# Sums of an MLP opened by the residual, one value projection moved into the stage before, one quantisation spread over three engines

## The chip, the cores and the metric

The kernel runs on one core of a Trainium2 chip. A core has TensorE (PE: matmuls and transposes into PSUM), VectorE (DVE), ScalarE (ACT), GpSimd (POOL), and SyncE (SP), which here issues the DMAs. The engines run side by side and wait for each other through semaphores. The metric is the device time of one execution in microseconds (us), the median of several runs. PE's clock has two levels, 1.2 and 2.4 GHz; the profile gives the granted clock as a share of 2.4 GHz.

## The reference, cut to what matters

Batch 1, 512 tokens, width 512, all float32. Three blocks are added to a residual x in turn.

```python
x = x + xattn(layernorm(x), ctx, masks)      # self-attention, cross-attention, MLP, each with residual and layer norm
x = x + attn(layernorm(x))                   # 16 heads of 32, causal
x = x + ffn(layernorm(x))                    # grouped-query attention (8 query, 2 key/value heads of 128), then 8 experts

# the end of xattn
ff = relu(x @ ffn_w1 + ffn_b1) @ ffn_w2 + ffn_b2        # 512 -> 2048 -> 512
x  = layer_norm(x + ff, ln3_g, ln3_b)

# attn, no biases
q = x @ Wq.T;  k, v = split(x @ Wkv.T)

# ffn: keys and values are quantised in groups of 128 (one head of one token) to 16 levels
def qgroup(w):
    scales = clip(max(w) - min(w), 1e-5) / 15
    base   = clip(round(-min(w) / scales), 0, 15)
    return (clip(round(w / scales) + base, 0, 15) - base) * scales
k = rope(qgroup(xn @ qgroup(w_k).T));  v = qgroup(xn @ qgroup(w_v).T)
q = rope(xn @ qgroup(w_q).T)
```

## The kernel before

One program, a row of stages, each a block in which every engine has an instruction list of its own; a stage begins when the engines have finished the one before. The order on each engine is the order of the code, and semaphores (`then_inc`, `wait_ge`) tie the lists together. The 512 tokens are four tiles of 128 rows (`TT` = 4). The stages in order: start, self-attention (`sa`), cross-attention (`ca`), MLP (`phase_mlp`), the third attention (`attn`, `phase_attention`), the projections of grouped-query attention (`phase_qkv`), that attention, the experts. The edit touches MLP, `attn` and `phase_qkv`.

**MLP.** 16 iterations n over slices of 128 hidden units. Operands are split into a rounded part and a rest (`hi`, `lo`), and three matmuls of a faster type make one product. In `phase_mlp`, iteration n runs the first layer of slice n (12 matmuls, L1002 to L1004, into `psH`) and the second layer of slice n-1 (12 matmuls, L1013), which adds into four PSUM sums `acc`, one per token tile, over the whole loop. PE opens the sums with four float32 matmuls of a zero tile (L984; POOL's memset L964 makes it) and closes them with four more (L1017). A float32 matmul shows as two passes in the profile. ACT copies the weights (L1030), takes the relu (L1055, L1056); DVE makes the weights' rests (L1077); POOL makes the hidden units' rest (L975). Beside this the loop quantises 16 pieces of weights for later stages: DVE extremes and scales (L835 to L848), ACT scales (L854), DVE rounds (L860), POOL turns back (L866), PE transposes (L992), ACT copies out (L1036). DVE's list also adds the bias `b2` to the residual `a` and a shift to `x`, a tile in each of the first four iterations (L1096, L1097).

After the loop DVE waits for `closed`, and works in two halves of two tiles: residual plus `acc` (L1103), statistics (L157, L160), ACT's square root (L196) with four small DVE steps behind it, gain (L1108), addition to x (L1112), statistics again, ACT's root again, normalisation (L186). PE transposes each normalised tile (L213), ACT copies it to `aT` (L220).

**`attn`.** PE projects q and k of the first four heads (L612, L629) from `aT`, ACT and DVE split them (L692, L700, L746), PE projects the values of all four tiles (L651, 16 matmuls), DVE copies them to `v_all` (L781). The loop's first scores (L381) wait for `v_copied` of all four.

**`phase_qkv`.** PE projects 12 groups of 512 columns (L1202): first keys and values of the four tiles, which ACT copies to `kv` (L1220), then q, two groups a tile (L1223). DVE quantises all of `kv` in one go, `quantise` (L1126 to L1140, on 2048 columns each), then rotates k of four tiles and q of four tiles (`rotate`, L1233 to L1237). Then ten heads, the two of k first: PE transposes (L1212) into one of two PSUM banks, ACT copies the rounded part (L1226), DVE makes the rest (L1255), and PE may use a bank again when DVE is through with it.

## Time and profile before

| | |
|---|---|
| median of three runs | 1521.7 us (1515.76 to 1526.73) |
| the profiled execution | 1520.1 us, its span 1518.3 us |
| PE busy | 1327.3 us (87%) |
| PE weight loads | 940.7 us (62%) |
| DVE busy | 1161.3 us (76%) |
| ACT busy | 1051.6 us (69%) |
| POOL busy | 836.7 us (55%) |
| chain that ended last | PE 38%, DVE 8%, issue 5%, POOL 3%, ACT 1% |
| mean granted clock of PE | 0.946 |

Of the span, MLP takes about 267.5 to 407.4 us, `attn` 407.4 to 551, `phase_qkv` 551 to 619, and the experts most of what is behind. A share of busy time is an average over stages; what an edit in a stage is worth is read from the timeline of that stage: who ends last before the next stage can begin.

In the rows below, a timeline row is: start in us, duration in us, engine, line, operation, output<-inputs, shapes, how many instructions are merged, and in brackets how long the engine had been idle and what ended that. PEld is a weight load, SPq a DMA issue.

### The profile page before, as it was taken

Reading aid. Unit: us, or ns where it says so; the run is one execution under the profiler, and the core shown is the slowest. Engines: PE = TensorE matmul, PEld = TensorE weight load, DVE = VectorE, ACT = ScalarE, POOL = GpSimd, SP = SyncE. Lnnn points to the kernel's source line nnn. Section 1 sums busy time; section 2 is a strip of 40 time slices with the busy share of each in tenths; the row PEclk is TensorE's granted clock in tenths of the full one; section 3 lists DMA queues with packets and bytes.
Section 4 is the critical chain, followed back from the end, with each engine's and each line's share of the span. In section 5 each row is a group of like instructions: output and inputs, shape, how many; then the busy total and the mean of one; then the engine's idle time right before and its main releaser. Section 6 shows DMA issues by size and latency. Waiting matters only on the chain.

```text
span 1518.3 us, 26295 instructions
## 1 busy us (share of the span) xinstructions
PE 1327.3 (87%) x7544; PEld 940.7 (62%) x7544; DVE 1161.3 (76%) x2424; ACT 1051.6 (69%) x2601; POOL 836.7 (55%) x1715
## 2 busy tenths in 40 slices
PE   7998788799489877896599999999999999999992
PEld 3565354577245533764477777777777777777771
DVE  3686366788544539758999999999999999999722
ACT  1674465577144521646599999999999999999920
POOL 1355245366022300225877778887878887787822
PEclk9999899899698989798699999999999999999996
DMA  9120530542100000221533333333333333333114
GB/s 325 30 85 2 188 111 26 151 134 92 35 21 15 2 8 0 84 84 59 204 108 122 125 108 124 125 126 114 118 124 125 123 114 118 126 126 113 34 52 135
DMA packets 61299, 148.73 MB, mean 98 GB/s; under 512 B 7152, under 2 KB 30192, under 8 KB 61040
## 3 DMA queue, kind: packets, MB, share of 16 engines
q1 hardware_dynamic: 59888, 142.93, 28.2%
q0 software_dynamic: 1280, 4.20, 0.9%
q8 instruction: 65, 1.06, 0.3%
q14 instruction: 66, 0.54, 0.1%
HBM read 136.10 MB, written 11.01 MB: 97 GB/s over the span
## 4 chain that ended last, share of the span: by engine, by line
PE 38%; DVE 8%; issue 5%; POOL 3%; ACT 1%; DMA 0%; POOLq 0%; DVEq 0%
PE moe_psH L1779 19%; PE moe_psY L1798 9%; DVE scales L1164 4%; PE moe_psT L1766 4%; PE moe_psV L1766 2%; PE moe_psU L1787 1%; PE moe_psY L1813 1%; POOL moe_tile L866 1%; DVE moe_tile L860 1%; POOL wT L866 1%; POOL sorted_in L1738 1%; ACT wT L854 1%; PE moe_psY L1758 0%; POOL moe_weights L1746 0%; DVE wT L860 0%
## 5 line engine op out<-in xcount | busy, mean ns | idle before, releaser
L866 POOL TENSOR_SCALAR moe_tile<-moe_tile,scales 128x128 f32<-128x128 f32 x672 | 294.8, 453 | 79.5 <-DVE moe_tile L860 79.5
L866 POOL TENSOR_SCALAR wT<-wT,scales 128x128 f32<-128x128 f32 x672 | 300.8, 461 | 63.2 <-DVE wT L860 63.1
L854 ACT ACTIVATE wT<-wT,scales 128x128 f32<-128x128 f32 x616 | 251.4, 489 | 14.7 <-DVE scales L1510 14.4
L854 ACT ACTIVATE moe_tile<-moe_tile,scales 128x128 f32<-128x128 f32 x616 | 251.5, 485 | 10.1 <-DVE scales L1510 9.6
L1779 PE MATMUL moe_psH<-moe_weights,wT 128*128 x840 | 218.2, 382 | 1.9 <-issue 1.9
L1779 PE MATMUL moe_psH<-moe_weights,moe_later 128*128 x840 | 215.6, 379 | 0.0
L1798 PE MATMUL moe_psY<-moe_weights,a 128*128 x420 | 198.9, 593 | 3.1 <-DVE moe_later L1548 3.1
L1164 DVE TENSOR_REDUCE scales<-wT 128x12 f32<-128x1536 f32 x112 | 195.2, 1743 | 0.0
L1164 DVE TENSOR_REDUCE scales<-moe_tile 128x12 f32<-128x1536 f32 x112 | 195.0, 1741 | 0.0
L1779 PEld LDWEIGHTS moe_psH<-moe_weights,moe_later 128*128 128x128 f32 x840 | 159.6, 190 | 21.7
L1779 PEld LDWEIGHTS moe_psH<-moe_weights,wT 128*128 128x128 f32 x840 | 150.7, 190 | 20.3 <-issue 3.0
L1641 ACT ACTIVATE moe_weights<-moe_psT 128x1024 f32<-128x1024 f32 x112 | 112.8, 1007 | 19.4 <-PE moe_psT L1766 19.4
L1798 PEld LDWEIGHTS moe_psY<-moe_weights,a 128*128 128x128 f32 x420 | 71.4, 190 | 51.6 <-issue 51.4
L450 POOL TENSOR_SCALAR sa_shifted<-sa_shifted,sa_row_inv 128x512 f32<-128x512 f32 x64 | 47.3, 757 | 78.0 <-DVE sa_row_inv L442 78.0
L450 POOL TENSOR_SCALAR attn_shifted<-attn_shifted,attn_row_inv 128x128 f32<-128x128 f32 (+3 forms) x64 | 32.8, 532 | 103.1 <-DVE attn_row_inv L442 103.1
L450 POOL TENSOR_SCALAR gqa_shifted<-gqa_shifted,gqa_row_inv 128x128 f32<-128x128 f32 (+3 forms) x32 | 16.4, 532 | 125.5 <-DVE gqa_row_inv L442 125.5
L1766 PEld LDWEIGHTS moe_psT<-ident,wT 128*128 128x128 f32 x448 | 54.3, 146 | 45.0 <-issue 28.9
L1548 DVE TENSOR_TENSOR oT_all<-oT_all,moe_psY 128x1024 f32<-128x1024 f32 x52 | 63.2, 1216 | 17.7 <-PE moe_psY L1798 17.6
L1766 PE MATMUL moe_psT<-ident,wT 128*128 128x128 f32 x448 | 60.9, 281 | 16.6 <-POOL wT L866 15.5
L1766 PEld LDWEIGHTS moe_psT<-ident,moe_tile 128*128 128x128 f32 x448 | 52.3, 141 | 31.8 <-issue 27.4
L1648 ACT ACTIVATE moe_weights<-moe_psV 128x512 f32<-128x512 f32 x112 | 66.4, 593 | 3.5
L1548 DVE TENSOR_TENSOR moe_later<-moe_later,moe_psY 128x1024 f32<-128x1024 f32 (+1 forms) x52 | 56.3, 1082 | 16.3 <-PE moe_psY L1798 15.1
(414 smaller groups left out, 2764.0 us busy)
## 6 DMA issues: line engine op xcount, KB each, us to landing
wT<-w_moe_dram SPq DMA_DIRECT2D x56, 768.0 KB, 4.3
moe_tile<-w_moe_dram SPq DMA_DIRECT2D x56, 768.0 KB, 4.3
wT<-enc_dram SPq DMA_DIRECT2D x16, 512.0 KB, 7.1
mlp_raw<-w_mlp_dram SPq DMA_DIRECT2D x32, 256.0 KB, 3.5
blocks<-w_attn_dram SPq DMA_DIRECT2D x16, 320.0 KB, 2.9
sorted_in<-causal SPq DMA_DIRECT2D x1, 3840.0 KB, 21.4
wT<-key_mask_dram SPq DMA_DIRECT2D x1, 2048.0 KB, 12.8
w_v<-ca_wkv_dram SPq DMA_DIRECT2D x4, 512.0 KB, 3.5
```

What stands on the lines that cost most here:

```text
L450: pool.tensor_scalar(p, p, self.row_inv[:, u:u + 1], 1.0, ALU.mult, ALU.mult).then_inc(self.probs_ready, 1)
L854: ins = act.activation(out[:, b, :], w[:, b, :], ACT.Relu, bias=s[:, BASE, b:b + 1], scale=s[:, INV, b:b + 1])
L860: return dve.tensor_scalar(w, w, 15.0, ROUND_UP, ALU.min, ALU.add)
L866: ins = pool.tensor_scalar(w[:, b, :], w[:, b, :], s[:, SHIFT, b:b + 1], s[:, SCALE, b:b + 1], ALU.add, ALU.mult)
L1164: ins = dve.tensor_reduce(self.scales_in(u)[:, which, :], self.tile[u % TILES][:, :, :], AXX, op)
L1548: ins = dve.tensor_tensor(mine, mine, psY[:, 0:len(some), :], ALU.add)
L1641: act.activation(weights[:, at:at + W13].rearrange("p (c two n) -> p two c n", c=KC, two=2), psT[:, :, :].rearrange("p two (c n) -> p two ...
L1648: act.activation(weights[:, w2_at(f, e):w2_at(f, e) + D], psV[:, :], ACT.Copy).then_inc(w2_ready, 1)
L1738: pool.indirect_dma_start(g["sorted_in"], bass.IndirectOffsetOnAxis(g["place"][:, k, t:t + 1], 0), hn[:, t, :], None).then_inc(g["rows_sor ...
L1766: ins = pe.transpose(to, tile[u % TILES][:, b, :], g["ident"][:, :])
L1779: ins = pe.matmul(psH[pair % 2][:, n, :, :].rearrange("p a n -> p (a n)"), tokens[c][:, s * P:(s + 1) * P], weights[:, ds(here + c * 2 * P ...
L1798: ins = pe.matmul(psY[:, n, :], upT[:, s, :], weights[:, ds(here + w2_at(f, 0), D)], start=True, stop=True)
```

## The change

- **MLP's sums.** No zero tile, no opening and no closing matmuls. `b2` is added to all four tiles of `a` in one DVE instruction in iteration 0 (`biased`). Behind the wait for the first hidden slice, in iteration 1, PE opens each sum with identity times `a` (four float32 matmuls). In the last iteration each tile's last matmul closes its sum and raises `closed`. The four sums are one tensor `acc`, and DVE reads statistics and the gain step from it; its residual additions fall away, and the first half starts when two tiles are closed.
- **Values of `attn`.** They are projected in MLP's tail, into `psH`, two tiles at a time behind the transposes of these tiles, and copied by ACT into an unused part of `oT_all` (`v_ahead`). `attn` has neither projection nor copy of values; `sa` keeps its own.
- **Quantisation of keys and values.** `quantise` is gone. DVE takes extremes tile by tile and one set of scales; ACT scales, DVE rounds, POOL turns back, tile by tile, with the helpers that the weights use; the rotations of k and q are interleaved with it. The heads' transposes go through four banks.

```diff
-            v_all = m.sb("v_all", [P, TT, D])
+            v_all = g["v_ahead"] if name == "attn" else m.sb("v_all", [P, TT, D])
...
-            else:
+            elif v_here:                       # v_here = name == "sa"
                 pe.wait_ge(v_loaded, 16)
...
-            for t in range(TT):
-                pe.matmul(acc[t][:, :], zero[:, 0:P], zero[:, :], start=True, stop=False, skip_group_check=True)
...
+                    if isinstance(n, int) and n == 1:
+                        pe.wait_ge(biased, 1)
+                        for t in range(TT):
+                            pe.matmul(acc[:, t, :], g["ident"][:, :], g["a"][:, t, :], start=True, stop=False, skip_group_check=True)
...
+                        if last_tile:
+                            ins.then_inc(closed, 1)
...
-                        for t in range(TT):
-                            ins = pe.matmul(acc[t][:, :], zero[:, 0:P], zero[:, :], start=False, stop=True,
-                                            skip_group_check=True)
...
+            for tiles in HALVES:
+                for t in tiles:
+                    pe.wait_ge(finished, t + 1)
+                    turn.tensor(pe, t, g["a"], g["ident"])
+                for t in tiles:
+                    pe.wait_ge(turn.copied, t + 1)
+                    wait(pe, v_copied, t - 1)
+                    for c in range(KC):
+                        ins = pe.matmul(psH[t % 2][:, :], g["aT"][:, c, t * P:(t + 1) * P], g["w_heads"]["v"][:, c, :],
+                                        start=(c == 0), stop=(c == KC - 1))
+                    ins.then_inc(v_ready, 1)
...
+            norm.scalar(act, HALVES[0])
+            norm.scalar(act, HALVES[0])
+            turn.scalar(act, 0, g["aT"])
+            turn.scalar(act, 1, g["aT"])
+            norm.scalar(act, HALVES[1])
+            copy_values(0)
+            norm.scalar(act, HALVES[1])
+            copy_values(1)
+            turn.scalar(act, 2, g["aT"])
+            turn.scalar(act, 3, g["aT"])
+            copy_values(2)
+            copy_values(3)
...
-                    dve.wait_ge(rows_loaded, 64)
-                    dve.tensor_tensor(g["a"][:, n, :], g["a"][:, n, :], rows["b2"][:, :], ALU.add)
+                    if n == 0:
+                        dve.wait_ge(rows_loaded, 64)
+                        dve.tensor_tensor(g["a"], g["a"], middle(rows["b2"][:, :], TT), ALU.add).then_inc(biased, 1)
...
-            dve.wait_ge(closed, 1)
             for tiles in HALVES:
-                for t in tiles:
-                    ins = dve.tensor_tensor(g["a"][:, t, :], g["a"][:, t, :], acc[t][:, :], ALU.add)
-                step(ins)
-                norm.statistics(step, tiles, g["a"], 1e-6)
+                dve.wait_ge(closed, tiles[-1] + 1)
+                norm.statistics(step, tiles, acc, 1e-6)
...
-                wait(pe, lo_copied, i - 1)
+                wait(pe, lo_copied, i - 3)
...
+                    if half == 0:
+                        act.wait_ge(scales_ready, 1)
+                        scale_groups(act, kv_flat, kv_flat, scales, groups_of(t)).then_inc(scaled, 1)
+                        act.wait_ge(ready, n + 1)
...
+            for t in range(TT):
+                pool.wait_ge(rounded, t + 1)
+                pool.sem_inc(begun, 1)
+                dequantise_groups(pool, kv_flat, scales, groups_of(t)).then_inc(dequantised, 1)
...
-            quantise(step, kv_flat, small)
+            for t in range(TT):
+                dve.wait_ge(kv_copied, t + 1)
+                ins = quantisation_extremes(dve, g["kv"][:, t, :, :], scales[:, :, 2 * KVH * t:2 * KVH * (t + 1)])
+            step(ins)
+            quantisation_scales(step, scales).then_inc(scales_ready, 1)
+            dve.wait_ge(loaded, 32)
+            round_rows(0)
+            rotate_q(0)
+            round_rows(1)
+            rotate_k(0)
+            rotate_q(1)
+            round_rows(2)
+            rotate_k(1)
+            rotate_q(2)
+            round_rows(3)
+            rotate_k(2)
+            rotate_k(3)
+            dve.sem_inc(rotated, 1)
+            rotate_q(3)
```

PE at the end of MLP and the start of `attn`, in the kernel before (`w_v,aT` is the value projection, `attn_psP<-aT,w_q` and `attn_psT<-aT,w_k` the projections of q and k, `hn_hi` rows are scores):

```order
L213 MATMUL mlp_turn<-ident,a 128x128 x16
...
L612 MATMUL attn_psP<-aT,w_q 128x512 x4
L629 MATMUL attn_psT<-aT,w_k 128x512 x4
L651 MATMUL attn_psS<-w_v,aT 128x512 x8
L651 MATMUL attn_psT<-w_v,aT 128x512 x4
L651 MATMUL attn_psO<-w_v,aT 128x512 x4
L381 MATMUL attn_psS<-hn_hi 128x128 x4
```

The same place of the changed kernel:

```order
L213 MATMUL mlp_turn<-ident,a 128x128 x8
L1025 MATMUL mlp_psH<-w_v,aT 128x512 x8
L213 MATMUL mlp_turn<-ident,a 128x128 x8
L1025 MATMUL mlp_psH<-w_v,aT 128x512 x8
...
L613 MATMUL attn_psP<-aT,w_q 128x512 x4
L630 MATMUL attn_psT<-aT,w_k 128x512 x4
L381 MATMUL attn_psS<-hn_hi 128x128 x4
```

All 16 value matmuls now stand ahead of q's and k's projection, eight of them between the two pairs of transposes, and the scores follow k directly.

ACT at the end of MLP in the changed kernel (`wT<-mlp_turn` copies out the last quantised weights, L196 are the square roots, L220 the turned tiles, L1063 the values):

```order
L1039 ACTIVATE wT<-mlp_turn 128x512
L1039 ACTIVATE wT<-mlp_turn 128x128
L196 ACTIVATE mlp_norm_small<-mlp_norm_small 128x2 x2
L220 ACTIVATE aT<-mlp_turn 128x4x128 x2
L196 ACTIVATE mlp_norm_small<-mlp_norm_small 128x2
L1063 ACTIVATE oT_all<-mlp_psH 128x512
L196 ACTIVATE mlp_norm_small<-mlp_norm_small 128x2
L1063 ACTIVATE oT_all<-mlp_psH 128x512
L220 ACTIVATE aT<-mlp_turn 128x4x128 x2
L1063 ACTIVATE oT_all<-mlp_psH 128x512 x2
```

Before, the four square roots stood together, ahead of the four turned tiles; now the last root stands behind the copy of the first tile's values.

## Rows read from the trace of the kernel before

**Rows 1.** Windows in MLP's loop and the third attention; columns in the first row

```profile
core 0: us, PE busy (x) PEld busy (x) DVE busy (x) ACT busy (x) POOL busy (x), PEclk, DMA share, GB/s
287.00:290.00 3.00, 1.94 (x8) 1.61 (x9) 2.96 (x6) 2.33 (x7) 1.01 (x1) 1.00 0.67 250
290.00:293.00 3.00, 1.12 (x5) 0.56 (x3) 2.50 (x4) 1.46 (x3) 2.94 (x6) 1.00 0.51 149
293.00:296.00 3.00, 2.95 (x11) 2.47 (x12) 2.69 (x8) 2.26 (x6) 1.24 (x1) 0.63 0.43 135
...
432.00:450.00 18.00, 13.47 (x90) 6.87 (x90) 9.98 (x44) 10.63 (x37) 4.85 (x11) 1.00 0.10 30
```

**Rows 2.** Timeline, the start of MLP

```profile
270.19 5.22 PE L984 MATMUL mlp_acc<-mlp_zero 128*128 128x512 f32 x8 [5.07 <-POOL mlp_zero L964]
...
271.35 1.89 DVE L1077 TENSOR_TENSOR mlp_w_lo<-mlp_raw,mlp_w_hi 128x512 fp32r<-128x512 f32 x3
...
277.22 0.69 DVE L1096 TENSOR_TENSOR a<-a,mlp_b 128x512 f32<-128x512 f32 x1 [1.09 <-DMA mlp_shift<-ln_b_dram]
...
282.34 1.15 ACT L1030 ACTIVATE mlp_w_hi<-mlp_raw 128x512 fp32r<-128x512 f32 x2 [2.79 <-DMA mlp_raw<-w_mlp_dram]
```

**Rows 3.** Timeline, early iterations of MLP's loop

```profile
288.15 0.68 DVE L1096 TENSOR_TENSOR a<-a,mlp_b 128x512 f32<-128x512 f32 x1
...
293.05 0.77 PE L992 MATMUL mlp_turn<-ident,mlp_quantised 128*128 128x128 f32 x5 [1.93 <-POOL mlp_quantised L866]
```

**Rows 4.** Timeline, the tail of MLP

```profile
377.47 2.04 ACT L854 ACTIVATE mlp_quantised<-blocks,mlp_scales 128x128 f32<-128x128 f32 x5 [0.37 <-DVE mlp_scales L848]
...
378.05 4.53 POOL L866 TENSOR_SCALAR mlp_quantised<-mlp_quantised,mlp_scales 128x128 f32<-128x128 f32 x10 [1.25 <-DVE mlp_quantised L860]
...
379.70 3.59 PE L1017 MATMUL mlp_acc<-mlp_zero 128*128 128x512 f32 x8
...
383.33 1.28 DVE L1103 TENSOR_TENSOR a<-a,mlp_acc 128x512 f32<-128x512 f32 x2 [3.21 <-PE mlp_acc L1017]
...
386.46 0.20 ACT L196 ACTIVATE mlp_norm_small<-mlp_norm_small 128x2 f32<-128x2 f32 x1 [0.35 <-DVE mlp_norm_small L166]
...
404.01 1.00 DVE L186 TENSOR_SCALAR a<-x,mlp_norm_mv,mlp_norm_small 128x512 f32<-128x512 f32 x2
...
406.62 0.60 ACT L220 ACTIVATE aT<-mlp_turn 128x512 f32<-128x512 f32 x1 [0.25 <-PE mlp_turn L213]
```

**Rows 5.** Timeline, the start of the third attention

```profile
407.52 6.51 PE L612 MATMUL attn_psP<-aT,w_q 128*128 128x512 f32 x8 [0.94 <-PEq L903]
...
432.07 0.33 PE L381 MATMUL attn_psS<-hn_hi 32*128 32x128 f32 x4 [0.88 <-DVE attn_v_all L781]
```

**Rows 6.** Timeline, the query, key and value stage

```profile
568.64 2.29 DVE L1126 TENSOR_REDUCE qkv_small<-kv 128x16 f32<-128x2048 f32 x1 [20.64 <-ACT kv L1220]
...
586.52 0.43 DVE L1233 TENSOR_TENSOR qkv_part<-kv,qkv_cos 128x256 f32<-128x256 f32 x1
...
591.92 1.23 DVE L1233 TENSOR_TENSOR qkv_part<-qkv_q,qkv_cos 128x1024 f32<-128x1024 f32 x1
...
595.40 0.60 ACT L1223 ACTIVATE qkv_q<-qkv_ps 128x512 f32<-128x512 f32 x1 [2.83 <-PE qkv_ps L1202]
...
606.10 0.68 DVE L1237 TENSOR_TENSOR qkv_q<-qkv_part 128x512 f32<-128x512 f32 x1
...
607.77 1.94 PE L1212 MATMUL qkv_ps<-ident,qkv_q 128*128 128x128 f32 x8 [10.56 <-DVE k_lo L1255]
...
618.16 0.69 DVE L1255 TENSOR_TENSOR q_lo<-qkv_ps,q_hi 128x512 fp32r<-128x512 f32 x1 [0.16 <-ACT q_hi L1226]
```

**Rows 7.** Groups of POOL and DVE in MLP (min/median/max ns; busy us, mean ns)

```profile
L866 POOL TENSOR_SCALAR mlp_quantised<-mlp_quantised,mlp_scales x80: 436/445/1229, 290.1 to 382.1; 128x128 f32<-128x128 f32 x80
...
L842 DVE TENSOR_TENSOR mlp_scales<-mlp_scales x16: 164/1159/1166, 274.7 to 375.2; 128x5 f32<-128x5 f32 x16
...
L847 DVE TENSOR_SCALAR mlp_scales<-mlp_scales 128x5 f32<-128x5 f32 x16 | 3.8, 237 | 0.5
```

More of the change, by code:

```diff
@@ L658, in _ @@
                     pe.wait_ge(k_lo_done, gr + 1)
-                if i == 0 and not strided:
+                if i == 0 and v_here:
                     pe.wait_ge(v_copied, TT)
@@ L963, in _ @@
         def _(pool):
-            pool.memset(zero[:, :], 0.0).then_inc(zeroed, 1)
             def each(n, f):
@@ L1012, in each @@
                         for a, b in ((hi, b_hi), (hi, b_lo), (lo, b_hi)):
-                            ins = pe.matmul(acc[t][:, :], a, b, start=False, stop=False, skip_group_check=True)
-                    ins.then_inc(out_done, 1)
-                    if isinstance(n, int) and n == N:
-                        for t in range(TT):
-                            ins = pe.matmul(acc[t][:, :], zero[:, 0:P], zero[:, :], start=False, stop=True,
-                                            skip_group_check=True)
-                        ins.then_inc(closed, 1)
+                            ins = pe.matmul(acc[:, t, :], a, b, start=False, stop=last_tile and a is lo, skip_group_check=True)
+                        if last_tile:
+                            ins.then_inc(closed, 1)
+                    if not last_tile:
+                        ins.then_inc(out_done, 1)
             steps(pe, each)
             pe.wait_ge(blocks_copied, U * N)
-            for t in range(TT):
-                pe.wait_ge(finished, t + 1)
-                turn.tensor(pe, t, g["a"], g["ident"])
+            pe.wait_ge(relu_done, N)
+            pe.wait_ge(g["v_loaded"]["attn"], 16)
+            for tiles in HALVES:
[9 more added lines that the diff above has]
+                    ins.then_inc(v_ready, 1)
         @block.scalar
@@ L1057, in _, with copy_values @@
             steps(act, each)
-            for tiles in HALVES:
-                norm.scalar(act, tiles)
-                norm.scalar(act, tiles)
-            for t in range(TT):
-                turn.scalar(act, t, g["aT"])
+            def copy_values(t):
+                act.wait_ge(v_ready, t + 1)
+                act.activation(g["v_ahead"][:, t, :], psH[t % 2][:, :], ACT.Copy).then_inc(v_copied, 1)
+            norm.scalar(act, HALVES[0])
[10 more added lines that the diff above has]
+            copy_values(3)
         @block.vector
@@ L1175, in phase_qkv @@
         q = m.sb("q", [P, TT, QH * HD])
-        small = m.sb("small", [P, 5, TT * 2 * KVH])
+        scales = m.sb("scales", [P, 6, TT * 2 * KVH])
         part = m.sb("part", [P, 2, QH * HD])
@@ L1182, in phase_qkv @@
         lo_copied = m.sem("lo_copied")
+        scales_ready, scaled, rounded, dequantised, begun = (
+            m.sem(n) for n in ("scales_ready", "scaled", "rounded", "dequantised", "begun"))
+        groups_of = lambda t: range(2 * KVH * t, 2 * KVH * (t + 1))
         hi_of = lambda h: g["q_hi"][:, h, :] if h < QH else g["k_hi"][:, h - QH, :]
@@ L1241, in _, with round_rows, rotate_k, rotate_q @@
             step = Steps(dve, dve_step)
[L1242 to L1249 removed]
+            def round_rows(t):
+                dve.wait_ge(scaled, t + 1)
+                round_groups(dve, kv_flat[:, 2 * KVH * t:2 * KVH * (t + 1), :]).then_inc(rounded, 1)
+            def rotate_k(t):
+                dve.wait_ge(dequantised, t + 1)
+                rotate(step, g["kv"][:, t, 0:KVH, :].rearrange("p h d -> p (h d)"), rope["cos"][:, t, :], rope["sin"][:, t, :], KVH)
+            def rotate_q(t):
                 dve.wait_ge(q_copied, 2 * t + 2)
                 rotate(step, q[:, t, :], rope["cos"][:, t, :], rope["sin"][:, t, :], QH)
+            for t in range(TT):
[17 more added lines that the diff above has]
+            rotate_q(3)
             dve.sem_inc(rotated, 1)
```

62 lines of the change are left out of this document (18 added, 44 removed).

## The prediction

> **What bounds the kernel now.** No engine is busy throughout, so I read the windows by stage first, then the timelines around the three edited places, and asked at each who is last.
>
> *The early MLP loop is DVE's, not PE's.* In the six microseconds from 287 PE is busy for 3.06 and then falls to 0.63 of its clock [rows 1]. Its wait of 1.93 us in front of a transpose ends on POOL [rows 3], which turns back what DVE rounded, and DVE's list up to there holds the addition of `b2`, 0.68 us [rows 3]. So PE has room in iterations 1 and 2, and DVE work taken out of iterations 1 to 3 moves the loop.
>
> *The tail of MLP is a chain on DVE.* The last sum is closed by 3.59 us of zero matmuls that DVE waits for, then two additions (1.28 us) lead each half [rows 4]. From 383.33 to 405.0 DVE works nearly without a pause, and PE idles behind it. ACT's last copy ends at 407.2 [rows 4].
>
> *The third attention starts on PE alone.* q's projection is 8 passes in 6.51 us [rows 5]; eight passes of the same shape took 3.59 us at 379.70 [rows 4], so q runs at the lower clock level, 1.2 GHz, after PE's idle time, and the upper level comes back by its end. The values' 32 passes follow k's, and the first scores come at 432.07, released by DVE's copy of the values [rows 5].
>
> *The query, key and value stage is a chain on DVE too:* quantisation 568.64 to 586.52, rotation of k to 591.92, of q to 606.8, while ACT has its last q copy done at 596.0 and PE then waits 10.56 us [rows 6].
>
> **MLP's loop, -1.8 us.** The opening zero matmuls (5.22 us from 270.19) go, and the first weights' rests are there at 272.0 (the first of the three in 1.89 us) [rows 2]. PE starts some 3 us earlier but at the low level, where a pass takes twice as long, so I give this 0 to 1 us. The opening by identity costs four float32 matmuls, 8 passes of 0.43 (3.59 / 8, less the last one's tail), 3.4 us. It stands where PE afterwards has 6.0 - 3.06 = 2.9 us of idle time [rows 1]; with the earlier start that covers it. Without any cover it would cost 3.4. The wide bias addition has 2048 columns; an operation of that width takes 2.29 us [rows 6], so from 277.22 it ends near 279.5, ahead of PE's need near 280. DVE's next work waits for ACT's copy, which waits for a DMA until 282.34 [rows 2]: hidden. In iterations 1 to 3 one addition of 0.68 each is gone; neighbours overlap a little, so 3 x 0.6 = 1.8 us off DVE's list, and PE follows it: the loop ends 1.8 us earlier.
>
> **MLP's tail, -4.7 us for DVE's end.** Without closing matmuls and without residual additions DVE could take statistics as soon as two sums are closed. Late next is ACT: in front of its first root stand the copies of the last quantised weights. POOL ends those at 378.05 + 4.53 = 382.6 [rows 4]; transposes (0.77 for five [rows 3]) and copies bring ACT to about 384.1, less 1.8 is 382.3, against the root at 386.46 [rows 4]. The first half gains 4.2, of which 1.8 is the loop's. The second half loses its additions, another 1.3. Against that, ACT's roots of the second half stand behind the copies of tiles 0 and 1 and of tile 0's values; I put 0.8 for both. DVE ends at 405.0 - 4.2 - 1.3 + 0.8 = 400.3. Reading the sums from PSUM in place of `a` from SBUF I cost at nothing: the additions read the same PSUM tiles at 0.64 each [rows 4].
>
> **Values and the attention's start, -14.0 us in all at the first scores.** Tiles 0 and 1 take 16 passes. PE idles there now. The first half ended halfway between 383.33 and 405.0, near 394.2 [rows 4]; less 4.2, with transposes and a copy, the values can start near 391.7. At the low level (0.85 a pass) first and rising on the way, as q's 8 passes did, they end near 400.4, just with DVE. Then ACT: copy of values, two turned tiles, 0.60 each [rows 4], to 402.3. Tiles 2 and 3 lie open on the path: from 401.8, 16 passes at 0.43 are 6.9, to 408.7; copy and change of stage 0.9: the attention starts at 409.6, 2.1 later than now. But PE comes in warm: q 3.4 instead of 6.5, k 3.4, then ACT's rounding 0.60, DVE's rest 0.69 and 0.25 of hand-over: first scores at 409.6 + 6.85 + 1.55 = 418.0, against 432.07 [rows 5]. That is 14.0 us, the 1.8 and the 4.7 included.
>
> **Query, key and value stage, -9.5 us.** Extremes of the first three tiles lie under PE's projections. The last tile's take two reductions of a quarter of 2.29 us; with seven small steps of up to 0.24 [rows 7] the scales stand near 571.4. ACT scales four groups at 0.41 (2.04 / 5 [rows 4]) in 1.7, DVE rounds 512 columns in 0.4, POOL turns back four groups of 0.445 [rows 7] in 1.8. A rotation of k costs (591.92 - 586.52) / 4 = 1.35, one of q (606.8 - 591.92) / 4 = 3.7 [rows 6]. q's tiles are copied, counted back from 596.0 by 16 passes of 0.43, at 575.4, 582.3, 589.1 and 596.0. Laid out: q0 575.4 to 579.2, k0; q1 582.3 to 586.0, k1; q2 589.1 to 592.9, rounding and k2 to 594.7, a wait for POOL, k3 595.9 to 597.2, q3 to 601.0. I add 0.5 for collisions with POOL: 601.5 against 606.8, or -5.3. Then ten heads: now two banks give two heads per 2.6 us, because PE's next 8 transposes (1.94 us, low level) wait for DVE [rows 6]. With four banks the bound is DVE, 0.65 a head, if PE is warm: 601.0 + 1.3 + 5.2 = 607.6; or PE, 0.97 a head, if it stays at the low level: 610.7. PE idles 3 us just before, so I take it low at first and rising: 609.3, against 618.85. That is -9.5, bounds -8.2 and -11.2.
>
> **Collision of POOL and DVE.** In MLP a group on POOL takes 445 ns in the median and 1229 at most, and a DVE step on five columns takes 1159 ns where POOL subtracts beside it [rows 7]. In the new stage DVE's rotations run beside POOL's 16 groups. In the layout above, DVE has idle time behind k0 and k1, so only the last two tiles' collisions can cost, about 0.5 us; were every group to stop DVE, it would be 16 x 0.445 = 7.1. The Trainium skill's page "SBUF — State Buffer", section "Who interferes with whom", states that a DVE instruction with two SBUF inputs and a GpSimd instruction that reads SBUF exclude each other, and that the loser is blocked for the whole instruction. By that rule, the trace agrees: the step of 1159 ns lies under a POOL subtraction.
>
> **Sum.** 14.0 + 9.5 = 23.5 us off the profiled execution's 1520.1 is 1496.6; the median of the runs is 1.6 above that execution, so 1498. Later stages move as they are, their loads being issued inside them.
>
> **Rivals.**
> *The opening of the sums is not hidden.* If PE, not DVE, led the early loop, 3.4 us would stand on the path and the 1.8 would be lost: 1498 + 5.2 = 1503. Against it stands PE's idle time; for it, that this time is 2.9 and not 3.4. 10%.
> *POOL and DVE in series in the key/value stage*: each of the 16 groups stops DVE's rotations for its whole length, as the 1159 ns step shows it can [rows 7]: 1498 + 7.1 - 0.5 = 1505. Against it: DVE pauses where most of them run. 12%.
> *PE stays at the low level through MLP's tail.* Tile 1's values end 5 us later, those of tiles 2 and 3 take 6.9 more plus 1 for transposes, q and k 6.8 more: 1498 + 19.7 = 1518. q's projection, which rose within 6.5 us of steady work [rows 5], speaks against the whole of it; a part is possible, PE pauses between the pairs of tiles. 10%, most of it between 1500 and 1510.
> *Slower than before:* the low level lasts into the attention's loop. There PE works 13.47 of 18 us at the full clock [rows 1]; at half it needs 27, 9 us more per window. With the tail's 19.7 the gain is used up after 8 us of such a loop, and from 40 us on it is slower by over 1%: 1538. Now the loop holds the full clock with the same pauses. 3%.
> *The change as forecast:* 63%, with its own range 1493 to 1503. Some 2% are left for what I have not seen.
>
> **Range and chances.** The bounds of the heads (-1.7, +1.3), collisions and ACT's waits at nothing (-1.3) and the spread of the runs give 1490 below; above, the range takes in the unhidden opening and POOL in series, to 1508. Under 1% of 1521.7, 15 us, a measurement can't tell it from no change; faster by over 1% means under 1506.5: the forecast, the first rival, most of the second and half of the third, 0.88. Within 1%: 0.10. Slower: 0.02.
>
> **What would show it.** Right: first scores some 14 us earlier after MLP's start; no idle time of PE between 290 and 293; ACT's first root right behind its copy of weights; q's 8 passes in 3.5 us; q's last rotation ending some 50 us after the stage's start rather than 55.5; the heads at less than 1 us each. Wrong: windows of MLP's tail at 0.5 with passes of 0.85 through tiles 2 and 3; rotations longer than 1.23 us an operation; PE, not DVE, awaited in iterations 2 to 4 of the loop.

## The result and the profile after

The changed kernel takes 1499.4 us in the median of four runs (1497.93 to 1500.83), the kernel before, run beside it, 1521.5: a ratio of 0.986, 95% interval 0.982 to 0.989. The profiled execution took 1500.6 us with a span of 1498.6. PE is busy for 1321.0 us (88%), DVE for 1149.7, ACT for 1058.4, POOL for 847.7, and PE's mean granted clock is 0.954.

Both spans hold spread from stretches that the change does not touch, so I read each stage against its own start. MLP's start is the row in which DVE begins to round `aT` (267.59 before, 269.79 after); the scores are the third attention's first, the third stage is that of queries, keys and values, and its end is the first matmul of the grouped attention behind it. Differences of start times in the timelines, in us:

| | before | after |
|---|---|---|
| last matmul into MLP's sums, behind MLP's start | 112.3 | 111.1 |
| ACT's first square root of the tail | 118.9 | 115.3 |
| DVE's end in MLP | 137.4 | 132.9 |
| q's projection of the third attention | 139.9 | 142.8 |
| first scores | 164.5 | 151.4 |
| first scores to the third stage | 119.2 | 118.0 |
| third stage, to the end of q's last rotation | 55.5 | 49.9 |
| third stage, to its end | 67.9 | 57.7 |
| MLP's start to that end, in all | 351.6 | 327.1 |

The edited stretch is 24.5 us shorter. Of this, 1.2 us lie between the first scores and the third stage, where nothing was edited; the edited parts gave 13.1 + 10.2 = 23.3. Ahead of MLP 2.2 us were lost and behind the stretch 2.6. Both are spread: MLP's start lies between 267.6 and 271.5 in the runs below, and in a second run of the changed kernel the part behind took 898.6 us, against 901.8 in the first and 899.1 before.

**MLP's loop.** Windows of the changed kernel, to be laid beside [rows 1]. MLP starts 2.2 us later here, so 290 to 293 of the kernel before is 292.2 to 295.2 of this one. The last two belong to the tail:

```profile
core 0: us, PE busy (x) PEld busy (x) DVE busy (x) ACT busy (x) POOL busy (x), PEclk, DMA share, GB/s
290.00:293.00 3.00, 3.00 (x15) 2.49 (x14) 2.97 (x6) 2.31 (x7) 1.55 (x2) 1.00 0.62 232
292.20:295.20 3.00, 1.92 (x9) 1.26 (x7) 2.45 (x4) 2.01 (x5) 2.99 (x6) 1.00 0.34 82
295.20:298.20 3.00, 2.99 (x16) 2.56 (x17) 2.73 (x9) 2.29 (x6) 1.20 (x1) 1.00 0.54 202
...
394.00:398.00 4.00, 4.00 (x8) 1.69 (x7) 3.06 (x11) 0.90 (x3) 0.00 (x0) 0.50 0.00 0
398.00:402.00 4.00, 4.00 (x11) 1.81 (x10) 3.49 (x12) 0.80 (x2) 0.00 (x0) 0.97 0.00 0
```

By the clock time 290 to 293 the hole is gone, but that is the shift of the start. Counted from MLP's start it is still there and smaller: PE is busy for 1.92 where it was for 1.12, and idle for 1.1 instead of 1.9. The granted clock, which fell to 0.63 behind the hole, stays at 1.00. Where the opening stands (timeline, the start of MLP, as [rows 2]):

```profile
278.73 2.29 DVE L1111 TENSOR_TENSOR a<-a,mlp_b 128x2048 f32<-128x2048 f32 x1 [0.40 <-DMA mlp_shift<-ln_b_dram]
...
282.25 3.70 PE L1002 MATMUL mlp_acc<-a,ident 128*128 128x512 f32 x8
...
285.07 1.15 ACT L1033 ACTIVATE mlp_w_hi<-mlp_raw 128x512 fp32r<-128x512 f32 x2 [4.34 <-DMA mlp_raw<-w_mlp_dram]
```

The wide addition of `b2` ends at 281.0, the opening takes 3.70 us from 282.25, and ACT waits for a DMA until 285.07: DVE's next work is not there sooner. This DMA, the second slice's weights, also differs between runs. It lets ACT go 15.28 us behind MLP's start here, 14.75 before (282.34 in [rows 2]), and 15.2 to 15.9 in the other runs with the changed sums. From there to the end of the sums it is 95.85 us here and 97.52 before, 1.7 less, while the table, which counts from MLP's start, shows 1.1.

**The tail and the attention's start** (timeline, against [rows 4, 5]):

```profile
381.11 1.28 DVE L157 BATCH_NORM_STATS2 mlp_norm_raw<-mlp_acc 128x6 f32<-128x512 f32 x2
...
384.40 0.77 ACT L1039 ACTIVATE wT<-mlp_turn 128x512 f32<-128x512 f32 x2 [1.39 <-PE mlp_turn L982]
385.05 0.20 ACT L196 ACTIVATE mlp_norm_small<-mlp_norm_small 128x2 f32<-128x2 f32 x1
385.29 0.17 DVE L170 RECIPROCAL mlp_norm_small<-mlp_norm_small 128x2 f32<-128x2 f32 x1 [2.42 <-ACT mlp_norm_small L196]
...
394.27 9.07 PE L1025 MATMUL mlp_psH<-w_v,aT 128*128 128x512 f32 x16
...
401.71 1.00 DVE L186 TENSOR_SCALAR a<-x,mlp_norm_mv,mlp_norm_small 128x512 f32<-128x512 f32 x2
...
404.52 7.13 PE L1025 MATMUL mlp_psH<-w_v,aT 128*128 128x512 f32 x16 [0.30 <-ACT aT L220]
...
412.59 3.67 PE L613 MATMUL attn_psP<-aT,w_q 128*128 128x512 f32 x8 [0.94 <-PEq L900]
...
421.20 0.33 PE L381 MATMUL attn_psS<-hn_hi 32*128 32x128 f32 x4 [1.51 <-DVE hn_lo L747]
```

DVE takes statistics from PSUM right behind the sums, then waits 2.42 us for the first root, which ACT gives right behind its copy of weights. The values of tiles 0 and 1 take 9.07 us from 394.27, at 0.50 of the clock at first and at 0.97 from 398 on, as the windows above show; those of tiles 2 and 3 take 7.13 at the upper level, and q's 8 passes 3.67 instead of 6.51. The first values end at 403.34, 0.6 us behind DVE's end at 402.71, so at this place PE and not DVE is last.

**The third stage** (timeline, against [rows 6]):

```profile
561.95 1.74 POOL L863 TENSOR_SCALAR kv<-kv,qkv_scales 128x128 f32<-128x128 f32 x4 [55.66 <-DVE kv L857]
...
575.23 2.14 POOL L863 TENSOR_SCALAR kv<-kv,qkv_scales 128x128 f32<-128x128 f32 x4 [5.16 <-DVE kv L857]
...
583.97 0.43 DVE L1237 TENSOR_TENSOR qkv_part<-kv,qkv_cos 128x256 f32<-128x256 f32 x1 [1.21 <-POOL kv L863]
...
588.41 0.68 DVE L1241 TENSOR_TENSOR qkv_q<-qkv_part 128x512 f32<-128x512 f32 x1
...
589.21 5.71 PE L1204 MATMUL qkv_ps<-ident,qkv_q 128*128 128x128 f32 x32 [2.74 <-DVEq L1278]
...
593.45 3.08 DVE L1281 TENSOR_TENSOR q_lo<-qkv_ps,q_hi 128x512 fp32r<-128x512 f32 x5 [0.16 <-ACT q_hi L1223]
...
596.85 0.30 PE L388 MATMUL gqa_psS<-k_hi,q_hi 128*128 128x128 f32 x1 [1.94 <-PEq L1162]
```

POOL turns back four groups in 1.74 us alone and in 2.14 beside DVE. k's last rotation waits 1.21 us for POOL. q's last rotation ends at 589.1; PE then runs 32 transposes without a pause, and DVE takes five heads in 3.08 us, 0.62 each.

### The profile page after: what moved, and what is told of

Same layout as the page of the kernel before. It is cut to its first block, busy times and chain, and to the rows that moved or that the text cites. A ratio compares the mean times of both kernels' runs of the same rounds, so it can differ in the third digit from the quotient of the medians.

```text
span 1498.6 us, 26324 instructions
## 1 busy us (share of the span) xinstructions
PE 1321.0 (88%) x7536; PEld 936.4 (62%) x7536; DVE 1149.7 (77%) x2417; ACT 1058.4 (71%) x2621; POOL 847.7 (57%) x1730
## 4 chain that ended last, share of the span: by engine, by line
PE 34%; DVE 13%; issue 6%; POOL 2%; ACT 1%; DMA 0%; POOLq 0%; DVEq 0%
PE moe_psH L1805 17%; PE moe_psY L1824 8%; DVE scales L1153 7%; PE moe_psT L1792 3%; PE moe_psV L1792 2%; POOL moe_tile L863 2%; PE moe_psY L1839 1%; PE moe_psU L1813 1%; DVE moe_tile L857 1%; DVE wT L857 1%; ACT wT L851 1%; DVE scales L1522 0%; POOL moe_weights L1772 0%; DVE moe_up L1563 0%; DVE scales L1534 0%
## 5 line engine op out<-in xcount | busy, mean ns | idle before, releaser
L851 ACT ACTIVATE moe_tile<-moe_tile,scales 128x128 f32<-128x128 f32 x616 | 251.6, 486 | 12.4 <-DVE scales L1536 12.3
L473 ACT ACTIVATE sa_shifted<-sa_shifted,sa_least 128x512 f32<-128x512 f32 x64 | 45.7, 715 | 27.4 <-DVE sa_least L431 26.9
## 6 DMA issues: line engine op xcount, KB each, us to landing
sorted_in<-causal SPq DMA_DIRECT2D x1, 3840.0 KB, 22.1
```

The costliest lines, as they stand in the source:

```text
L473: act.activation(p, p, ACT.Exp, bias=self.least[:, u:u + 1], scale=-1.0, accum_out=self.row_sum[:, u:u + 1]).then_inc(self.exps_done, 1)
L851: ins = act.activation(out[:, b, :], w[:, b, :], ACT.Relu, bias=s[:, BASE, b:b + 1], scale=s[:, INV, b:b + 1])
```

## The experiments

All kernels were made from the changed one; times are medians, ratios are against the kernel before, run beside each. That kernel's own median was 1521.5 to 1524.9 in the four sets of runs, so rows are compared by ratio and by stage, not by time. Stages are read from each run's own trace as above.

| run | time | ratio (95%) | sums end | DVE's end | scores | scores to third stage | third stage | in all |
|---|---|---|---|---|---|---|---|---|
| changed | 1499.4 | 0.986 (0.982, 0.989) | 111.1 | 132.9 | 151.4 | 118.0 | 57.7 | 327.1 |
| changed, again | 1498.1 | 0.985 (0.982, 0.987) | 110.9 | 132.7 | 151.1 | 118.4 | 57.4 | 326.8 |
| old third stage | 1511.4 | 0.993 (0.990, 0.995) | 111.4 | 133.2 | 151.6 | 118.4 | 67.9 | 337.9 |
| values in the attention | 1507.8 | 0.988 (0.985, 0.991) | 111.4 | 132.7 | 158.7 | 116.5 | 57.2 | 332.5 |
| old sums | 1506.3 | 0.989 (0.987, 0.990) | 112.8 | 137.9 | 155.6 | 119.5 | 57.2 | 332.3 |
| three additions back | 1500.1 | 0.984 (0.982, 0.986) | 113.2 | 135.0 | 152.7 | 117.6 | 57.0 | 327.2 |
| no opening | 1502.5 | 0.985 (0.984, 0.987) | 111.2 | 132.9 | 151.5 | 118.6 | 57.4 | 327.5 |
| opened twice | 1501.9 | 0.985 (0.983, 0.986) | 111.9 | 134.1 | 151.9 | 119.5 | 57.2 | 328.6 |
| two banks | 1504.8 | 0.987 (0.985, 0.989) | 111.1 | 133.2 | 151.2 | 119.9 | 61.1 | 332.2 |
| root first | 1500.9 | 0.983 (0.981, 0.985) | 111.2 | 131.0 | 148.7 | 119.3 | 57.2 | 325.1 |
| values in iterations 0, 1 | 1499.4 | 0.983 (0.982, 0.985) | 111.2 | 133.0 | 143.3 | 125.0 | 57.4 | 325.6 |
| values in iterations 2, 3 | 1490.2 | 0.979 (0.976, 0.981) | 111.0 | 132.7 | 144.1 | 119.1 | 57.5 | 320.7 |
| the last, and root first | 1489.7 | 0.978 (0.976, 0.980) | 111.1 | 130.9 | 141.4 | 120.4 | 57.0 | 318.7 |

**How far one run can be read.**

> The changed kernel itself, run once more beside the three that follow, so that their times and stages are read against it on the same chip. Theory: the stages as in its first profile (sums 111.1, DVE's end 132.9, first scores 151.4 behind MLP's start; 118.0 from first scores to the query, key and value stage; 57.7 there), each within 0.5, but the stretch between first scores and the next stage within 1.5, since it showed 116.5 to 119.5 in kernels that don't touch it. Rival: that stretch is the same within 0.3 for one program, and its differences are made by the edits ahead of it.

Every stage came back within 0.4 us. The stretch from the scores to the third stage moved by 0.4 for one program, and by 116.5 to 119.9 over the kernels that leave it alone. The granted clock falls to its lower level in other places there from run to run, of one program too: from 486 to 492 it was 1.00 in the first run and 0.61 in the second. The edits ahead can't have made that difference, since the program is the same; whether they add others, two runs can't say. Differences under 2 us in that stretch are not explained here.

**The third stage put back.** `phase_qkv` and `quantise` of the kernel before, in the changed kernel.

> The changed kernel with the query, key and value stage of the kernel before put back (quantisation and rotations one after the other on DVE, two banks for the heads); all else as changed. Theory (the new stage is worth what its trace shows, from the stage's start to the next stage's first matmul 57.67 us against 67.88): 10.2 us longer than the changed kernel, so near 1509.6, with q's last rotation 55.5 us behind the stage's start and the heads at 1.3 us each. Rival (part of the gain in the stage is given back later, since the next stage's first matmuls and loads only start earlier and wait there): 5 us longer or less, near 1504.

The stage took 67.87 us, q's last rotation ended 55.49 behind its start, as in the kernel before to 0.01, and the whole is 10.9 longer, by the ratios 10.7 to 12.3. The gain of this part is all kept; the rival falls.

**Its banks alone.**

```diff
-                wait(pe, lo_copied, i - 3)      # and ps[i % 4] in three places
+                wait(pe, lo_copied, i - 1)      # and ps[i % 2]
```

> The changed kernel with the heads' transposes of the query, key and value stage through two banks again; all else as changed. Theory (PE's next transposes wait for DVE to empty a bank): the last rotation as now, from its end to the next stage's first matmul 12.4 us as in the kernel before instead of 7.8, 4.6 us longer, near 1504. Rival (the gain there came from PE's clock, which the interleaved rotations keep up, or from DVE alone): 1 us longer or less.

From the end of q's last rotation to the stage's end it took 12.4 us again instead of 7.8: the 4.6 of the theory. The rotation itself ended 1.2 us earlier in this run, so the stage is 3.4 longer. In five other runs with four banks the rotation ended as early, 48.6 to 48.8 behind the stage's start, and the heads took 8.4 to 8.5; beside those the banks are worth 3.9. Timeline of the heads:

```profile
594.04 1.94 PE L1204 MATMUL qkv_ps<-ident,qkv_q 128*128 128x128 f32 x8 [0.65 <-DVE q_lo L1281]
...
596.63 1.94 PE L1204 MATMUL qkv_ps<-ident,qkv_q 128*128 128x128 f32 x8 [0.65 <-DVE q_lo L1281]
```

Two heads per 2.59 us, and the eight transposes of each pair of heads take 1.94 us at a granted clock of 0.50 (594 to 599), while in the changed kernel four such pairs ran in 5.71 at 0.72 (589 to 595). Banks and clock can't be told apart here: with two banks PE waits 0.65 us for DVE between the pairs and shows the lower level, with four it does neither. Of the 10.2 us, 3.9 to 4.6 are the banks' and the rest, 5.6 to 6.3, the split's.

**The values put back in the attention.**

```diff
-            v_all = g["v_ahead"] if name == "attn" else m.sb("v_all", [P, TT, D])
+            v_all = m.sb("v_all", [P, TT, D])
-        v_here = name == "sa"
+        v_here = not strided
...
```

(with the projection and copy of the values taken out of MLP's tail)

> The changed kernel with the values of the third attention projected and copied in its own stage again; sums and query, key and value stage as changed. Theory: DVE ends MLP's tail where it does now (132.9 us behind MLP's start), q and k start some 2.5 us later at the lower clock level and the 32 value passes stand in front of the first scores as in the kernel before, 24.6 us from the attention's start to the scores: scores at 160.0 instead of 151.4, 8.6 us longer, near 1508. Rival (what brought the scores forward is the shorter tail on DVE alone; the 16 passes of tiles 2 and 3 cost in the tail what they save here): under 4 us longer, near 1503.

```profile
405.89 5.44 PE L613 MATMUL attn_psP<-aT,w_q 128*128 128x512 f32 x8 [0.94 <-PEq L904]
...
429.37 0.33 PE L381 MATMUL attn_psS<-hn_hi 32*128 32x128 f32 x4 [0.87 <-DVE attn_v_all L782]
```

q's 8 passes, behind PE's idle time, took 5.44 us against 3.67, and the scores came 7.3 us later than in the changed kernel. The stretch behind was 1.4 shorter, so 5.4 are left in all; the medians say 3.5 to 5. That lies between theory and rival: at the scores the move is worth 7.3, not 8.6, and in the time some 5; the 1.4 lie in the stretch whose spread is up to 2.

**The sums put back.** Opened and closed by zero matmuls, `b2` tile by tile, the residual added in the tail.

> The changed kernel with MLP's sums opened and closed by zero matmuls again, b2 added tile by tile in iterations 0 to 3 and the residual added by DVE in the tail; values and the query, key and value stage as changed. Theory (DVE's list and the closing matmuls set the tail): the first root 3.6 us later behind MLP's start than now (115.3 to 118.9), the second half another 1.3 later, first scores 4 to 5 us later, near 1504. Rival (behind the first half PE's value passes, not DVE, set the attention's start, so DVE's later end is partly covered): 2 us longer or less.

```profile
382.28 3.59 PE L1015 MATMUL mlp_acc<-mlp_zero 128*128 128x512 f32 x8
...
385.91 1.29 DVE L1122 TENSOR_TENSOR a<-a,mlp_acc 128x512 f32<-128x512 f32 x2 [3.20 <-PE mlp_acc L1015]
...
389.04 0.20 ACT L196 ACTIVATE mlp_norm_small<-mlp_norm_small 128x2 f32<-128x2 f32 x1 [0.35 <-DVE mlp_norm_small L166]
```

DVE's first addition waits 3.20 us for the closing matmuls, as in [rows 4], the root comes 4.1 later behind MLP's start than in the changed kernel, DVE ends 5.0 later and the scores come 4.2 later. The theory holds; 0.9 us of DVE's delay is covered by PE's value passes, the rival's mechanism at a smaller size (shown with the root below). Put back one by one, the three parts return 10.9 + 5.4 + 5.2 = 21.5 of the 24.5 us. Of the other 3, 1.6 are missing at the first scores, where the two parts ahead of them return 7.3 + 4.2 of 13.1; the rest is within the spread of the stretch behind.

**Who leads the early loop.** Three runs. First, three additions of 512 columns on DVE in iterations 1 to 3:

```diff
+                    else:
+                        dve.tensor_tensor(spare[:, :], rows["b2"][:, :], rows["gain"][:, :], ALU.add)
```

> The changed kernel with three additions of 512 columns put back on DVE in iterations 1 to 3 of MLP's loop, where the kernel before added b2; here they write to a spare tile and nobody waits for them. Theory (DVE's list leads the early loop): the last matmul into the sums 1.1 to 1.8 us later than now (111.15 us behind MLP's start), time 1 to 2 us longer. Rival (PE leads the early loop since the opening was moved into it, or the first loads do): no difference there, 111.2 within 0.4.

Second, without the opening:

```diff
-                            pe.matmul(acc[:, t, :], g["ident"][:, :], g["a"][:, t, :], start=True, stop=False, skip_group_check=True)
...
-                            ins = pe.matmul(acc[:, t, :], a, b, start=False, stop=last_tile and a is lo, skip_group_check=True)
+                            ins = pe.matmul(acc[:, t, :], a, b, start=opens and a is hi and b is b_hi, stop=last_tile and a is lo, skip_group_check=True)
```

> The changed kernel without the four matmuls by the identity that open MLP's sums: the first matmul of each tile opens its sum, so the residual and b2 are missing from the result. 8 passes, 3.4 us, are gone from PE in iteration 1; all else as changed. Theory (the opening lies wholly in PE's idle time, DVE leads): the last matmul into the sums at 111.1 behind MLP's start within 0.4, as now, time the same. First rival (it is covered in part: with three additions put back the sums ended 2.1 us later than in the changed kernel, yet against the kernel before the change gained only 1.1): 1.0 us earlier, 110.1. Second rival (PE leads the early loop): 3.4 us earlier, 107.7.

Third, the opening issued twice:

```diff
-                        for t in range(TT):
+                        for t in [*range(TT), *range(TT)]:
                             pe.matmul(acc[:, t, :], g["ident"][:, :], g["a"][:, t, :], start=True, stop=False, skip_group_check=True)
```

> The changed kernel with the four opening matmuls issued twice, the second time opening the sums anew: 8 more passes, 3.4 us, on PE in iteration 1; all else as changed. It shows where the cover ends. Theory (PE's waits for POOL in the loop, 2.8 us in seven pieces, are the cover that is left): they vanish first, so the sums end 0.6 us later, at most 1.4 later if only the 2.05 of the first three iterations serve: 111.7 to 112.5. Rival (no cover is left, PE leads since the change): 3.4 us later, 114.5, time 1503.

PE's waits for POOL from 270 to 380 (us in total, times, longest), of the changed kernel:

```profile
PE mlp_turn L982 <- POOL mlp_quantised L863: 2.8, 7, 1.1
PE mlp_acc L1008 <- POOL mlp_hT_lo L969: 0.4, 1, 0.4
```

with the additions back:

```profile
PE mlp_turn L983 <- POOL mlp_quantised L863: 4.5, 7, 1.6
```

without the opening:

```profile
PE mlp_turn L982 <- POOL mlp_quantised L863: 3.0, 7, 1.4
PE mlp_acc L1005 <- POOL mlp_hT_lo L969: 1.9, 3, 1.3
```

and with two of them, with ACT's wait for the second weights in its timeline:

```profile
PE mlp_acc L1002 <- POOL mlp_hT_lo L969: 0.9, 1, 0.9
PE mlp_turn L982 <- POOL mlp_quantised L863: 0.3, 2, 0.2
```

```profile
287.35 1.15 ACT L1033 ACTIVATE mlp_w_hi<-mlp_raw 128x512 fp32r<-128x512 f32 x2 [5.08 <-DMA mlp_raw<-w_mlp_dram]
```

Three additions put the end of the sums 2.1 us later, 1.9 counted from the weights' arrival, so 0.6 to 0.7 each, and PE's wait for transposes grows from 2.8 to 4.5: DVE leads. Without the opening the sums end at 111.16 against 111.13; PE's waits for POOL grow by 1.7, and another 1.0 appears behind DVE. With a second opening the waits for transposes shrink to 0.3 and the sums end 0.7 later. In this run the second weights arrived 15.89 us behind MLP's start, 0.6 later than in the changed kernel, the opening began 0.6 later too (13.02 against 12.46), and from the weights to the end of the sums it is 95.97 against 95.85. So the second opening itself costs 0.1 rather than 0.7, and at least 2.7, more likely some 3.3 us of cover were left behind the first.

In all three runs the theory of a leading DVE holds, and the rivals of a leading PE fall. The size was missed once: the additions cost 2.1 at the sums where 1.1 to 1.8 were expected. Nor did the forecast 1 to 2 us arrive in the time. Of the 2.1 us 1.2 arrive at the scores, 0.1 in all, and the ratio, 0.984, is no worse than the changed kernel's; the rest is lost in the spread behind the scores.

**What is late next in the tail.**

```diff
+                if isinstance(n, int) and n == N + 2:
+                    norm.scalar(act, HALVES[0])
                 if live(n - 3):
                     for u, unit in enumerate(UNITS):
...
-            norm.scalar(act, HALVES[0])
             norm.scalar(act, HALVES[0])
```

> The changed kernel with ACT's first square root of MLP's tail placed ahead of the copies of the last quantised weights instead of behind them; nothing else moves. Theory (DVE's wait of 2.42 us in the tail ends on ACT's place in line, and all that follows hangs on DVE): first root 2.4 us earlier behind MLP's start (115.3 to 112.9), DVE's end and the first scores 2.4 earlier, time near 1497. Rival (behind the first half PE's value passes, which rise from the lower clock level, set the attention's start): DVE's end earlier, but the first scores by under 1 us, time the same.

```profile
383.93 0.20 ACT L196 ACTIVATE mlp_norm_small<-mlp_norm_small 128x2 f32<-128x2 f32 x1
384.16 0.17 DVE L170 RECIPROCAL mlp_norm_small<-mlp_norm_small 128x2 f32<-128x2 f32 x1 [0.27 <-ACT mlp_norm_small L196]
...
400.73 1.00 DVE L186 TENSOR_SCALAR a<-x,mlp_norm_mv,mlp_norm_small 128x512 f32<-128x512 f32 x2
...
402.68 7.13 PE L1025 MATMUL mlp_psH<-w_v,aT 128*128 128x512 f32 x16 [0.23 <-ACT aT L220]
```

DVE's wait for the root is 0.27 instead of 2.42, DVE ends 1.9 us earlier and the scores come 2.8 earlier. So ACT's place in line was what came last, as the prediction had it. That the scores gain 0.9 more than DVE settles the rival: it holds for 0.9 us. From DVE's end to the first open value pass it is 0.95 us here, and the same 0.95 with the old sums and with the additions back; in the changed kernel it is 1.81, because there the values of tiles 0 and 1 end behind DVE. Without that 0.86 the scores move exactly as DVE's end does in all three runs.

In all only some 2 us stay, and the medians can't tell the two kernels apart; where the rest goes in the attention is not settled.

**The open values of tiles 2 and 3.** Moved into the attention's iterations 0 and 1 first:

```diff
+                if name == "attn" and i in (LATE, LATE + 1):      # LATE = 0
+                    wait(pe, v_copied, i - LATE)
+                    for c in range(KC):
+                        ins = pe.matmul(core.psO[0][:, :], g["aT"][:, c, (i - LATE + 2) * P:(i - LATE + 3) * P], w["v"][:, c, :],
+                                        start=(c == 0), stop=(c == KC - 1))
+                    ins.then_inc(v_ready, 1)
...
```

> The changed kernel with the values of tiles 2 and 3 (16 passes, 7.1 us that lie open between MLP and the third attention) moved into the attention's first two iterations, behind the scores there, into the bank of the outputs, which is free until iteration 3; ACT copies them. Theory (PE has idle time at the start of that loop, 4.3 of the 15 us from 419): first scores 7.7 us earlier, and 3 to 5 of it are given back between first scores and the next stage; time 3 to 5 us shorter, near 1495.5. Rival (PE leads the loop's start, so the passes cost the same wherever they stand): scores 7.7 earlier, the stage 7 to 8 longer, time within 1 of the changed kernel.

```profile
411.38 3.70 PE L671 MATMUL attn_psO<-w_v,aT 128*128 128x512 f32 x8
...
418.45 0.40 PE L382 MATMUL attn_psS<-hn_hi 32*128 32x256 f32 x4
...
419.69 3.70 PE L671 MATMUL attn_psO<-w_v,aT 128*128 128x512 f32 x8 [0.61 <-ACT oT_all L728]
```

The scores came 8.1 us earlier and 7.0 were given back; 1.2 to 1.5 us are left in all. PE has no pause between the first scores and those of iteration 1: the values push q's next projection, and that the scores. The rival of a leading PE holds there. The changed kernel's trace shows where PE does pause, in iterations 2 and 3 (timeline, and windows with columns as above):

```profile
434.00 0.89 PE L396 MATMUL attn_psT<-ident,attn_shifted 128*128 128x128 f32 x4 [1.43 <-POOL attn_shifted L450]
...
438.36 1.51 PE L396 MATMUL attn_psT<-ident,attn_shifted 128*128 128x128 f32 x6 [0.92 <-POOL attn_shifted L450]
```

```profile
432.00:438.00 6.00, 3.73 (x29) 1.96 (x29) 5.03 (x21) 4.44 (x14) 2.33 (x5) 0.81 0.13 40
438.00:444.00 6.00, 5.64 (x43) 4.19 (x44) 3.25 (x16) 4.48 (x16) 4.16 (x8) 0.62 0.00 0
```

So the same 16 passes went to the end of these two iterations, through q's and k's bank:

```diff
+                if name == "attn" and i in (2, 3):
+                    pe.wait_ge(k_lo_done, 2)
+                    wait(pe, v_copied, i - 2)
+                    for c in range(KC):
+                        ins = pe.matmul(psP[:, :], g["aT"][:, c, i * P:(i + 1) * P], w["v"][:, c, :],
+                                        start=(c == 0), stop=(c == KC - 1))
+                    ins.then_inc(v_ready, 1)
...
```

> The changed kernel with the values of tiles 2 and 3 (16 passes) projected at the end of iterations 2 and 3 of the third attention, through q's and k's bank, which is free there, instead of between MLP and the attention; ACT copies them at the start of iterations 3 and 4. Theory (in the first two iterations PE is filled by q's and k's next projections, and passes put there push the scores; in iterations 2 and 3 it waits for POOL and falls to the lower clock level): first scores 8 us earlier as with the values in iterations 0 and 1, but only 2 to 4 of it given back, time 4 to 6 shorter, near 1495. Rival (the loop gives back 7 again, wherever the passes stand): within 1.5 of the changed kernel.

```profile
423.97 3.60 PE L671 MATMUL attn_psP<-w_v,aT 128*128 128x512 f32 x8
...
427.40 0.60 PE L396 MATMUL attn_psT<-ident,attn_shifted 128*128 128x128 f32 x4
...
429.78 3.70 PE L671 MATMUL attn_psP<-w_v,aT 128*128 128x512 f32 x8
```

Windows of the same iterations, columns as above:

```profile
424.00:430.00 6.00, 6.00 (x38) 3.09 (x38) 3.51 (x15) 3.93 (x12) 1.84 (x4) 1.00 0.09 27
430.00:436.00 6.00, 5.98 (x49) 3.37 (x48) 3.74 (x17) 4.97 (x15) 2.71 (x5) 1.00 0.00 0
```

PE works through, at 1.00 of the clock where it had 0.81 and 0.62. The scores came 7.3 earlier and 1.1 of it was given back, which is no more than the spread of that stretch. In all 6.4 us are left, and by the medians the kernel is 8 us faster than the changed one beside it (0.979 against 0.985, intervals apart). An estimate of where the passes went: from the transpose ahead of them to q's next projection, PE is busy for 7.95 of 10.31 us in the changed kernel (432.57 to 442.88) and for 12.01 of 12.03 here (423.97 to 436.00). Some 2.4 us went into pauses, and PE's other work took some 3 us less at the upper level. With the root first as well:

> The kernel of the run before with ACT's first square root ahead of the copies of the last quantised weights as well. Theory (both shorten the way to the first scores, one by 2.7, one by 8): scores 10.8 us earlier than in the changed kernel, 140.6 behind MLP's start, time 5 to 8 shorter, near 1493. Rival (what the root brings is given back in the attention, as 1.3 of its 2.7 seemed to be): no shorter than the run before by over 1 us.

In all it is 1.9 us shorter than the run before, by the medians 0.5: the rival can't be excluded. These two are the fastest of the study.

## Why the prediction was right, step by step

**MLP's loop, -1.8.** Against the kernel before the sums end 1.1 us earlier (1.4 in the second run), against the run with the old sums 1.7 to 1.9. Counted from the arrival of the second weights it is 1.7 to 1.8 (95.85 and 95.73 against 97.52), so the term was sized right and 0.4 to 0.5 of it was lost to the later DMA, which the prediction did not have. DVE leads, each addition is worth 0.6 to 0.7, and the opening costs nothing, all as argued. The first rival, the unhidden opening, is out: leaving it away moved nothing. Its sign of being right, no idle time of PE between 290 and 293, came true only because MLP started 2.2 us later.

**The tail, -4.7.** It was -4.5, and that close by two misses that offset each other: the first root came 3.6 earlier against 4.2 forecast, and the second half gave 0.9 where 1.3 - 0.8 = 0.5 was forecast. ACT's copies of the weights were the next to be late, by 2.42 us. Reading the sums from PSUM cost nothing: two statistics in 1.28.

**First scores, -14.0.** They came 13.1 earlier. The attention's start is where 0.8 was lost: 142.8 behind MLP's start where the steps gave 409.6 - 267.59 = 142.0. Four small terms, three ahead of that start and one behind it, were short by 0.2 to 0.3 each, above all from DVE's end to the first open value pass, 1.8 and not 1.5, and those passes, 7.13 and not 6.9. The first of these two has a cause: the values of tiles 0 and 1, which were to end just with DVE, ended 0.6 behind it. PE reached the upper level within the first tiles' values and kept it, so the third rival, the lower level through the tail, did not come.

**The third stage, -9.5.** It was -10.2: rotations -5.6 against -5.3, the heads 7.8 us as laid out, and even the wait for POOL ahead of k's last rotation has the 1.2 us of the layout. POOL and DVE in series, the second rival, did not come: four of POOL's groups took 2.14 us beside DVE's rotations and 1.74 alone, and DVE's operations grew by at most 0.06. The Trainium skill's page "SBUF — State Buffer", section "SBUF: two separate sides", has the loser blocked for the whole instruction. This trace agrees only in part: 1.04 us of DVE's two-input operations ran under POOL's four (0.42, 0.34, 0.28), and POOL lost 0.4.

**The slower rival** needed the lower level to stay in the attention's loop. It did show there, 0.81 and 0.62 in the windows above. But it shows in the kernel before as well, in the same two iterations counted from the first scores (columns as above):

```profile
442.90:448.90 6.00, 3.05 (x29) 1.61 (x29) 5.02 (x21) 4.47 (x14) 2.34 (x5) 1.00 0.10 29
448.90:454.90 6.00, 5.00 (x42) 3.40 (x43) 3.15 (x16) 4.36 (x16) 4.45 (x8) 0.66 0.00 0
```

So the premise that the loop holds the full clock was wrong: [rows 1] stop at 450, before the fall to 0.66. The stretch was 1.2 us shorter, not longer.

**The sum.** 23.5 were forecast. The edited parts gave 23.3, the whole stretch 24.5, and the medians 22.1 in the first runs and 25.1 in the second. The mechanisms are those of the prediction; that the sum agrees to 0.2 is partly luck, since 0.9 too little at the scores meets 0.7 too much in the third stage. The prediction took the tail's open passes as given. That they could go into the attention's waits and its stretch at the lower clock, for 6 us more, it did not see.

## What to carry to other kernels

Ask of a hidden cost how long its cover is, and measure that by doubling the work, not only by leaving it out: here one opening cost 0.0 us and the second 0.1, beside 0.6 of a late DMA. Work that lies open between two stages can go to the first place behind them where its engine waits for another; here that was not the first iteration of the pipeline but the third and fourth, where the transposes wait for POOL. Put back each part of a change alone, and read stages and windows against their own start: stretches that nobody touched moved by up to 3 us, and windows at the same clock time showed a hole gone that had moved and shrunk.

## What the hardware showed beside this

The same 16 passes of values cost 7.1 us between the stages, 7.0 in iterations 0 and 1, and 1.1 in iterations 2 and 3, where differences under 2 us are within the spread. There they fill waits for POOL, and PE shows the upper clock level, 1.00 against 0.81 and 0.62. The transposes behind them run faster too, four in 0.60 us where the changed kernel took 0.89.
